# A state-space mixer: the decayed x of each chunk moves from GpSimd to VectorE

### Which function is being tuned?

```python
x = x + 0.5 * ffn(layernorm(x))          # three blocks, 4-bit weights
x = x + mixer(layernorm(x))              # state-space layer; the change is here
x = x + 0.5 * ffn(layernorm(x))
# mixer, per head h (32 heads of 64 columns), per chunk c, with x already scaled by dt
A_cum = cumsum(A, axis=-1)                          # A = -exp(A_log) * dt
Yd   = einsum('bclhn,bcshn,bhcls,bcshp->bclhp', C, B, exp(segsum(A)), x)
decay_states = exp(A_cum[..., -1:] - A_cum)
states = einsum('bcshn,bhcs,bcshp->bchpn', B, decay_states, x)
state_in[c + 1] = exp(A_cum[c, -1]) * state_in[c] + states[c]
Yoff = einsum('bcshn,bchpn,bhcs->bcshp', C, state_in, exp(A_cum))
y = layernorm((Yd + Yoff) * silu(z)) @ W_out
```

### What does the change do?

The product is the same; another engine's stream issues it. VectorE makes `xdec` of chunks 0 and 1 after the last `xdt` of the first loop, chunk 2 after the state add of step 0 and chunk 3 after that of step 1. The waits stay, but the one on `xdt` stands at chunk 0 alone.

```diff
+    def dve_xdec(e, t, q):
+        k = 4 * t + q
+        if q == 0:
+            e.wait_ge(s["xdt"], 16 * (t + 1))
+        e.wait_ge(s["dg"], t + 1)
+        if k >= 2:
+            e.wait_ge(s["stmm"], 4 * (k - 1))
+        d0 = (t % 2) * 256 + q * 32
+        e.tensor_tensor(
+            out=xdec[:, (q % 2) * DI:(q % 2 + 1) * DI].rearrange("p (h v) -> p h v", h=32),
+            in0=xdt[:, q * DI:(q + 1) * DI].rearrange("p (h v) -> p h v", h=32),
+            in1=dgt[:, d0:d0 + 32].unsqueeze(2).to_broadcast([128, 32, 64]),
+            op=OP.mult).then_inc(s["xdec"], 1)
...
             if n < 4:
                 for j in range(13, 16):
                     dve_xdt(e, n, j)
+                dve_xdec(e, n, 0)
+                dve_xdec(e, n, 1)
             if t >= 0:
                 dve_gvar(e, t)
             if n < 4:
                 for kind, tt, i in loop2_units(t):
                     if kind == "st":
                         dve_sadd(e, n, i)
+                        if i < 2:
+                            dve_xdec(e, n, i + 2)
                     elif kind == "o":
                         dve_out(e, t, i)
...
             if n < 4:
                 for q in range(4):
-                    pool_xdec(e, n, q)
                     pool_sgm(e, n, q)
                     if t >= 0 and q:
                         pool_out(e, t, q - 1)
```

More of the change, by code:

```diff
@@ L1661, in pool_elhs @@
                         ).then_inc(s["elhs"], 16)
[L1663 to L1674, removed]
     def pool_sgm(e, t, q):
```

### What did one profiled run look like?

How to read it: one execution, slowest core, us unless ns; L and a number is a source line. 1 busy time by engine, 2 the same in 40 slices (tenths; PEclk the granted TensorE clock), 3 DMA queues, 4 the chain that set the end, 5 groups by cost and what they waited for, 6 DMA issues and landing times.

```text
span 1730.5 us, 25443 instructions; the slowest of 8 cores (1718.2 to 1730.5 us)
## 1 busy us (share of the span) xinstructions
PE 1477.5 (85%) x7459; PEld 651.8 (38%) x7459; DVE 952.6 (55%) x1308; ACT 824.5 (48%) x1210; POOL 382.1 (22%) x519
## 2 busy tenths in 40 slices
PE   1576989999988659789899999989894888999997
PEld 0122334334343224344444444444341333444443
DVE  4875767586587645357435823753741344243355
ACT  1025344334455336568528743863721544545452
POOL 0100001121133234713741482136020000000000
PEclk9588999999999789999999999999996899999999
DMA  5765454667655354323352345235147001210045
GB/s 163 232 175 122 105 123 105 150 141 158 158 196 207 122 182 120 109 73 91 111 192 90 101 133 175 91 97 189 56 124 223 0 1 49 80 43 0 1 145 172
DMA packets 90075, 207.76 MB, mean 120 GB/s; under 512 B 12708, under 2 KB 22344, under 8 KB 87976
## 3 DMA queue, kind: packets, MB, share of 16 engines
q1 hardware_dynamic: 72920, 147.94, 28.8%
q0 software_dynamic: 15424, 56.40, 11.8%
q10 hardware_dynamic: 1600, 1.80, 0.4%
HBM read 175.27 MB, written 53.87 MB: 132 GB/s over the span
## 4 chain that ended last, share of the span: by engine, by line
PE 67%; DVE 10%; issue 8%; DMA 7%; ACT 4%; POOL 2%; SPq 1%; ACTq 1%; DVEq 0%; POOLq 0%
PE ps L462 33%; PE ps L535 12%; PE ps L687 5%; PE ps L546 3%; PE ps L418 2%; PE ps L657 2%; PE ps L608 1%; PE ps L609 1%; PE ps L374 1%; ACT ybuf L1300 1%; PE ps L394 1%; DMA ybuf<-lbr 1%; PE ps L404 1%; DMA out<-xh 1%; DMA out<-xr 1%
## 5 line engine op out<-in xcount | busy, mean ns | idle before, releaser
L462 PE MATMUL ps<-hb,wbuf 128*128 128x512 bf16 x1536 | 370.1, 400 | 70.5 <-DVE hb L799 27.8
L462 PE MATMUL ps<-ybuf,wbuf 128*128 128x512 bf16 x1536 | 349.0, 385 | 19.1 <-DVE hb L912 10.4
L535 PE MATMUL ps<-hb,wi 128*128 128x512 bf16 x1120 | 269.8, 390 | 23.0 <-DMA wi<-winb 11.5
L462 PEld LDWEIGHTS ps<-hb,wbuf 128*128 128x128 bf16 x1536 | 152.7, 102 | 282.0 <-issue 127.6
L462 PEld LDWEIGHTS ps<-ybuf,wbuf 128*128 128x128 bf16 x1536 | 151.0, 99 | 208.7 <-issue 36.6
L1283 ACT ACTIVATE ybuf<-ps,bc_sb 128x512 bf16<-128x512 f32 x192 | 128.6, 685 | 187.2 <-PE ps L462 187.2
L912 DVE SCALAR_TENSOR_TENSOR hb<-ps,bc_sb,hb 128x512 bf16<-128x512 f32 x192 | 141.2, 748 | 116.6 <-PE ps L462 116.2
L535 PEld LDWEIGHTS ps<-hb,wi 128*128 128x128 bf16 x1120 | 110.1, 100 | 162.3 <-issue 43.9
L1300 ACT ACTIVATE ybuf<-ybuf,lnb_sb,lnw_sb 128x512 bf16<-128x512 bf16 x192 | 138.4, 804 | 0.3
L897 DVE TENSOR_TENSOR sqb<-ybuf 128x2048 bf16<-128x2048 bf16 x48 | 60.5, 1279 | 139.3 <-ACT ybuf L1283 139.2
L1566 POOL DMA_DIRECT2D wdq<-wbuf x48 | 27.2, 566 | 402.8 <-DVE wbuf L857 216.7
(11 more groups left out here) (170 smaller groups left out, 2054.7 us busy)
## 6 DMA issues: line engine op xcount, KB each, us to landing
wi<-winb SPq DMA_DIRECT2D x140, 256.0 KB, 2.9
qi<-wqt SPq DMA_DIRECT2D x48, 512.0 KB, 8.3
xh<-xin SPq DMA_DIRECT2D x16, 1024.0 KB, 10.2
wo<-woutb SPq DMA_DIRECT2D x64, 256.0 KB, 3.5
out<-xh POOLq DMA_DIRECT2D x14, 1024.0 KB, 6.2
wdq<-wbuf POOLq DMA_DIRECT2D x48, 256.0 KB, 6.6
wbuf<-wdq SPq DMA_DIRECT2D x48, 256.0 KB, 9.9
cd<-cdgb SPq DMA_DIRECT2D x72, 128.0 KB, 2.1
```

Source lines behind the costliest of these rows:

```text
L462: mm = e.matmul(out=bank(G % 3), lhsT=wtile(call, w, dc)[:, och * 128:och * 128 + 128], rhs=hchunk(dc, t) if which == 1 else ychunk(n, dc) ...
L535: mm = e.matmul(out=ubank(u), lhsT=wslot(u)[:, dc * 128:(dc + 1) * 128], rhs=hchunk(dc, t), start=dc == 0, stop=dc == 7)
```

### How fast was the old version?

| | |
|---|---|
| time, median of 3 runs | 1732.93 us (1730.16 to 1752.09) |
| profiled execution / span of its slowest core | 1732.04 us / 1730.5 us |
| spans of the 8 cores | 1718.2 to 1730.5 us |
| TensorE busy | 1477.5 us, 85% |
| VectorE busy | 952.6 us, 55% |
| ScalarE busy | 824.5 us, 48% |
| GpSimd busy | 382.1 us, 22% |
| the chain that ended last | TensorE 67%, VectorE 10%, issue 8%, DMA 7%, ScalarE 4%, GpSimd 2% |

### What was predicted before the run?

TensorE was taken to bound the mixer, except round the first chunk's state stage, where a chain of waits does. About 5 us off that path gave 1733 - 5 = 1728 us, 1721 to 1735 in 8 of 10.

### Did it help?

Run time stayed within half a per cent, down by 0.4%.

The changed kernel took 1725.56 us against 1732.42 us for the kernel before in the same comparison: ratio 0.996, 95% interval 0.9942 to 0.9977. A second comparison of the same two, run with the experiments, gave 0.9979 (0.9958 to 1.0001), that is 3.6 us; the medians of all its runs were 1730.36 against 1735.61 us. Where both intervals hold, the change is worth some 4 to 7 us, well within 2%. Runs in which the cores of a die had a lower granted clock count in the medians, but are left out of the ratios.

What follows compares the result with a forecast made beforehand.

Steps and rivals of the forecast that it cites:

- Only the first block counts: State stages of the other three chunks: no gain expected; TensorE waits for decayed x only in the first, twice, 6.2 us.
- The price that the prediction had feared: Beside GpSimd's scaling VectorE's product costs 3.6 us, some 2 x 3 us per chunk return: about 1746 us; over 2% slower 0.02.
- From step to step TensorE's z projections lead: First chunk's state stage: after the change TensorE's ten z units, not GpSimd, pace the sequence of state steps.
- the 7.6 us between GpSimd's steps: First chunk: GpSimd's steps start 7.6 us apart, 3.6 for a product plus 4.0 for the state's scaling.
- about 5 us off the path: First chunk's state stage: last add ends near 736 us instead of 740.9, perhaps 1 us more from TensorE's clock.
- The first product was set at 2.2 us on VectorE: First chunk: product taken at 2.2 us, between 1.28 and 2.7; TensorE starts its state matmuls about 1.4 us sooner.
- The last add was forecast to end near 736 us: End of first chunk's state stage: paced by TensorE's ten z units, the last add ends near 736 instead of 740.9 us.
- TensorE's clock right behind the stretch: Perhaps 1 us more gained where TensorE idles less and stays at its full clock.

### Why was the prediction right, and one term of it too large?

**The main cause.** The kernel is faster because in the first of four blocks GpSimd no longer makes the decayed x (`xdec`) between the state steps (the prediction calls the blocks chunks). The stretch from that block's last scaled x (`xdt`) to the first decay matmul, which opens TensorE's work on the block's output in the next first loop and waits for the state's last add, fell from 31.5 to 28.7 us on the median of 8 cores (31.5 to 32.3 before, 28.2 to 29.2 after). With VectorE making the product in that block alone, the stretch was 28.8 us and the kernel took 0.9982 of the time before (0.9968 to 0.9996), 3.1 us less. With VectorE making it in the other three blocks alone, the stretch stayed at 31.5 us and the time at 1.001 (0.9987 to 1.0034).

**The forecast of 1728 us was met, but that alone confirms little.** The range of 1721 to 1735 us would have held no effect as well (1732.4 us before). The measured differences of 6.9 and 3.6 us lie on both sides of the 5 that were forecast, while the stretch that the forecast was about gave 2.8.

**Only the first block counts: right.** The prediction expected nothing from the other three, since TensorE had waited for the decayed x in the first alone and VectorE had idle time for the new work there. The idle times shrank (before the variance of block 2 from 12.88 to 6.38 us, on each trace's slowest core) and did not vanish, and the stretch from first state matmul to next decay matmul stayed at 53.9, 53.9 and 53.5 us. The price that the prediction had feared did come, since beside GpSimd's scalings the product took 3.1 us in the median and up to 5.86; but in these blocks TensorE waited for it nowhere.

**From step to step TensorE's z projections lead: right, but they did so before as well.** The prediction read the 7.6 us between GpSimd's steps (product 3.6, scaling 4.0) as the pace that the change would remove. The state steps 2 and 3 began on TensorE 13.70 and 21.47 us after the last scaled x before, 13.45 and 21.22 after: that pace was TensorE's own already, 32 z matmuls between two steps. Behind step 1, TensorE waited for a product only in front of step 4, 0.84 us. The timeline of before (start, us, engine, line; idle before in brackets):

```profile
715.26 8.15 PE L535 MATMUL ps<-hb,wi 128*128 128x512 bf16 x32
...
724.11 7.07 PE L535 MATMUL ps<-hb,wi 128*128 128x512 bf16 x32
...
736.34 1.02 PE L673 MATMUL ps<-xdec,btm 128*128 128x512 bf16 x4 [0.84 <-POOL xdec L1670]
```

The 2.8 us come from the two ends. Step 1 starts 0.5 us sooner (4.08 to 3.56). Step 4 starts another 0.8 us sooner, since it no longer waits for the last product. And from step 4 to the decay matmul pass 3.2 us instead of 4.7, since the last four scalings no longer start behind that product. An earlier first add is worth nothing: with the second product put behind it, it started 2.0 us sooner and the stretch was not shorter (29.1 us).

**The term that was too large: "about 5 us off the path".** It measured 2.8 us. It had two parts.

- The first product was set at 2.2 us on VectorE, 1.4 us less than on GpSimd; step 1 came only 0.5 us sooner. Undisturbed VectorE needs 2.28 us, but in its place it took 3.1, because GpSimd, now free, scales the state at the same moment. With that scaling left out the product took 2.29 us and step 1 came 0.84 us sooner; 0.4 us of it reached the decay matmul. So a part of what GpSimd's release should have given back went into the two engines' wait for each other: 0.4 of the about 2 us that were missing.
- The last add was forecast to end near 736 us in the time of the traced core, where it had ended at 740.9. On the median core it ended 28.5 us after the last scaled x, which is 738.0 us on that scale (709.5 + 28.5). Step 4 came at 25.5 us, behind step 1 (3.56) and 22.0 us of TensorE's own work; then follow 0.5 us of hand-over and four adds of 2.48 us in all. The estimate did not add these up, and that is the larger part.

**What stays.** With no product at all in the first block (its state matmuls read the scaled x, so the decay is left out there) the stretch is 24.96 us and the time 0.9949 of the kernel before (0.9932 to 0.9966). That bounds what any place for the product can give: 3.75 us of the stretch, of which the first product and its hand-over are 3.3.

**What is open.** The change as a whole measured 6.9 us in one comparison and 3.6 us in another; the stretch explains 2.8 us. Both intervals hold ratios of 0.9958 to 0.9977, which is 7.3 to 4.0 us of 1732.4, so 1.2 us or more may come from elsewhere. There is a hint of where. The way from the first decay matmul to the second block's first state matmul took 108.8 and 108.9 us on the mean of 8 cores in the two kernels in which GpSimd makes the first block's product, and 105.9 to 107.9 in the six traces in which VectorE makes it or nobody does. But single cores of one kernel differ by 4 us and more, so that this is not shown.

One candidate is TensorE's clock right behind the stretch, for which the prediction had allowed 1 us. The stretch of 11 us from the first decay matmul on each trace's slowest core, before and then after (length, busy us of PE, PEld, DVE, ACT and POOL with instruction counts, granted clock, DMA share, GB/s):

```profile
741.00:752.00 11.00, 10.98 (x55) 4.88 (x56) 2.54 (x5) 5.24 (x10) 1.13 (x6) 0.84 0.01 1
```

```profile
737.60:748.60 11.00, 10.95 (x63) 5.21 (x64) 3.51 (x6) 6.81 (x14) 1.13 (x6) 1.00 0.08 18
```

The granted clock was 0.72 to 0.87 of full speed on the eight cores before and 1.00 on all eight after: a part of the stretch was run at 1.2 GHz before, the whole at 2.4 GHz after. TensorE had idled 3.27 us ahead of it before and 1.76 us after on these two cores. But the way from there to the next block's last scaled x took 93 to 100 us before and 92 to 97 us after depending on the core, with means of 95.7 and 94.9 us, so that a gain of 1 us there can't be told from scatter. And in the kernel without the first scaling the granted clock behind the stretch was 0.84 to 0.87 on six of eight cores, as before the change, while the same way took 94.4 us in the mean. So the clock is not shown to be the cause, and this trace speaks against it.

### What carries over to other kernels?

When an engine's stream holds two jobs of a recurrence, ask which job is on the chain at each step, not how long both take together: here 7.6 us per step of GpSimd looked like the pace, TensorE's own work hid all but the first and the last product, and a quarter of the moved instructions brought all of the effect that could be measured. Bound a move first by leaving the moved work out of the one stretch that counts: without it the stretch took 24.96 us instead of 31.5, so that 6.5 us was the most that any move could give there. Before giving work to another engine, look at what the released engine will do at that moment, and whether the two engines then hold each other up.

### What did the runs show of the hardware?

**VectorE's product and GpSimd's scaling excluded each other, and the wait was longer than the work at one place.** The product took 2.28 us at the least, 3.1 us behind one scaling under way, and 5.86 us where GpSimd began the first of four scalings just before it (timeline of after, third block):

```profile
1018.88 4.04 POOL L1689 TENSOR_TENSOR state<-state,dgt 128x512 f32<-128x512 f32 x4
1019.22 5.86 DVE L1172 TENSOR_TENSOR xdec<-xdt,dgt 128x2048 bf16<-128x2048 bf16 x1
...
1025.00 0.69 DVE L1193 TENSOR_TENSOR ps<-ps,grr 128x512 f32<-128x512 f32 x1
```

The four scalings ran at their undisturbed 4.04 us, and the product ended 2.16 us after them, about its own length: it waited through all four, though three of them began after it had been issued. In the first block it got in behind one. No run shows what decides between the two. Off the critical path the wait cost nothing that shows: the stretch of that block stayed at 53.9 us. The Trainium skill, "SBUF — State Buffer", section "Who interferes with whom", says that a VectorE instruction with two SBUF inputs contends with a GpSimd instruction that reads SBUF, and calls the port pair for which they contend an exclusive lock. The traces agree: 2.16 us is near 2.28, and in the kernel without the first scaling the two products beside which none ran took 2.29 us each.

**The product ran at little more than half the pace of a dense one of the same size**: 2.28 us against 1.28 us for the 128x2048 product whose inputs are both dense and in bf16 (a square, the same tensor twice). The slower one's second input is in f32 and broadcast; no run separates these causes. The Trainium skill, "VectorE: DVE Perf Modes", section "The perf-mode tier table (the rule you actually need)", gives 2293 ns for a `tensor_tensor` of 2048 f32 elements from SBUF and 1224 ns in bf16. The measured 2.28 us agrees with the first, though only one input is f32, and 1.28 us is near the second.
